# Causal softmax maxima taken per block of 128 keys, with some chunks copied by ScalarE and folded on GpSimd

### What does this kernel compute?

```python
qkv = x @ W_qkv.T                                   # x: 4 x 1024 x 128
scores = einsum('bhqd,bhkd->bhqk', q, k) * scale - slopes * (pos_k - pos_q)
scores = where(pos_k > pos_q, finfo.min, scores)    # causal
out = einsum('bhqk,bhkd->bhqd', softmax(scores), v) @ W_o.T
# then: layer norms, a ternary network, a gated scan, a network with a
# shared expert and one of 8 experts chosen per token
```

### What does the change do?

The scores for the maxima are cut otherwise: the 144 causal blocks of 128 x 128 of an iteration fill 36 full chunks of four blocks (28 off the diagonal, 8 on it, taken in pairs), and VectorE writes one maximum per block into a table, which a reduction joins. Consecutive chunks alternate between the two partition halves. The masks of a diagonal chunk are made ahead of its products by two matmuls of 256 columns. Four of the 36 chunks are copied by ScalarE into SBUF; GpSimd folds each pair of copies from 512 to 128 columns in six operations, and VectorE takes the rest. The join comes at the end of step 6 and the transposition at the end of step 8 (before: 3 and 5), and the chunks of the second iteration that are made before the first exponential are 15 (before: 26). In the projection, unrolled, VectorE subtracts from PSUM, ScalarE makes the middle part in place of a full copy, and the subtraction of the low part moves from GpSimd to VectorE. The splits of the later weights lie at later steps, and two orders in the token layers change. The diff, cut to its core:

```diff
+WIDTHS = (GROUP // 2, GROUP // 4)
+FOLD_OPS = 3 * len(WIDTHS)
...
+DIAGONAL_COLUMNS = (0, 3, 4, 7)
+SPANS = [((1, 0, 1), (3, 0, 3)), ((2, 0, 2), (6, 4, 2)), ((4, 0, 4),), ((5, 0, 4),), ((5, 4, 1), (7, 4, 3)), ((6, 0, 4),), ((7, 0, 4),)]
+SPAN_PLACES = (39, None, 16, 48, 55, 24, 59)
...
+        if kind == "D":
+            found.append(next(diagonal))
+        else:
+            found.append(next((plain if kind == "L" else copied)[half]))
+            half = 1 - half
...
-MAX_JOIN, TURN_MAX = TURN_OUT[1] + 1, TURN_OUT[1] + 3
+MAX_JOIN, TURN_MAX = TURN_OUT[0], TURN_OUT[0] + 2
+STEP_PATTERN = ("LLL", "DDL", "CLL", "DDC", "LLL", "LLL", "LLL", "LLL", "LLL", "DDL", "DDC", "LLC")
+FOLD_STEPS = {11: [(0, 0)], 0: [(0, 1), (0, 2)], 1: [(0, 3), (0, 4)], 2: [(0, 5)],
+              3: [(1, 0)], 4: [(1, 1), (1, 2)], 5: [(1, 3), (1, 4), (1, 5)]}
+TAKE_STEPS, FIRST_TAKES = {4: 0, 6: 1}, {16: 0, 26: 1}
+STEP_ORDER = [(MAX_JOIN + 1 + k) % NSTEPS for k in range(NSTEPS)]
+FIRST_PATTERN = "CLLCLLCLLC" + "DDLLLL" * 4 + "LL"
+CHUNK_LIST, FIRST_LIST = max_chunks("".join(STEP_PATTERN[s] for s in STEP_ORDER)), max_chunks(FIRST_PATTERN)
+NCHUNKS, RING_BANKS, FOLDS = len(CHUNK_LIST), 3, 2
...
+class Chunk:
+    def __init__(self, i, r):
+        table = CHUNK_LIST if i else FIRST_LIST
+        self.kind, head, which = table[r]
+        self.copied, self.half = self.kind == "C", head % 2
+        self.head, self.which = head, which
+        heads = (head, head + 2) if self.kind == "D" else (head,)
+        spans = ((which, which, 1), (which + 1, which + 1, 1)) if self.kind == "D" else SPANS[which]
+        self.pieces = [(j,) + span for j in heads for span in spans]
+        self.made = NCHUNKS * i + r
+        self.copy = 4 * i + sum(chunk[0] == "C" for chunk in table[:r])
+    def maxima(self, table):
+        at = self.half * 2 + self.head // 2
+        if self.kind == "D":
+            h = self.which // 2
+            return table[:, at:at + 2, h:h + 5:4, DIAGONAL_COLUMNS[h]]
+        first = SPAN_PLACES[self.which]
+        if first is None:
+            return table[:, at, 1:4:2, 4:6]
+        return table[:, at, :, :].rearrange("p r c -> p (r c)")[:, first:first + 4].rearrange("p (x y) -> p x y", x=2)
+class Fold:
+    def __init__(self, i, m):
+        self.number = 2 * i + m
+        self.slot, self.side = m, m
+    def maxima(self, table):
+        table = table[:, :, :, :].rearrange("p (a h) r c -> p h a (r c)", a=2)
+        return table[:, self.side, :, SPAN_PLACES[-1]:SPAN_PLACES[-1] + 4]
...
-    later = (r[:, None] < q[None, :]).astype(np.float32)
+    later = (r[:, None] < r[None, :]).astype(np.float32)
     later[HALF - 1] = 1.0
-    one = np.stack([first, second, later], 1)
+    one = np.concatenate([first, second] + [later] * QUAD, 1)
...
-            def body(t, i, u, c):
-                for which in range(2):
-                    _, mid, low = (part[:, u, which, p, c * GROUP:(c + 1) * GROUP] for p in range(PARTS))
-                    pool.wait_ge(rested, 4 * t + 2 * which + 2)
-                    pool.tensor_tensor(low, rest[c][:, which, :], mid, ALU.subtract).then_inc(split, 1)
-            groups(pool, body)
...
+            def high(t, u, c, which):
+                act.wait_ge(projected, 3 * t + which + 1)
+                act.activation(parts_of(u, c, which)[0], ps[:, c, which, :], ACT.Copy, scale=SCALE[which]).then_inc(high_made, 1)
+            def mid(t, u, c, which):
+                act.wait_ge(rested, 2 * t + which + 1)
+                act.activation(parts_of(u, c, which)[1], rest[c][:, which, :], ACT.Copy).then_inc(mid_made, 1)
+            for t, u, c in PIECES:
+                if c == 0 and t >= 2 * CHUNKS:
+                    act.wait_ge(parts_out[u], OUTS)
+                high(t, u, c, 0)
+                high(t, u, c, 1)
+                mid(t, u, c, 0)
+                act.wait_ge(projected, 3 * t + 3)
                 act.activation(
-                    n.values[:, bass.ds(t * GROUP_TILES, GROUP_TILES), :]
+                    n.values[:, t * GROUP_TILES:(t + 1) * GROUP_TILES, :]
                     .rearrange("p t (h c) -> p t h c", h=HEADS)[:, :, :, 0:HDIM],
                     ps[:, c, 2, :].rearrange("p (t h c) -> p t h c", t=GROUP_TILES, h=HEADS),
-                    ACT.Copy).then_inc(copied, 1)
-            groups(act, body)
+                    ACT.Copy).then_inc(values_made, 1)
+                mid(t, u, c, 1)
...
+            def left(t, u, c, which):
+                dve.wait_ge(high_made, 2 * t + which + 1)
+                dve.scalar_tensor_tensor(rest[c][:, which, :], ps[:, c, which, :], SCALE[which], parts_of(u, c, which)[0],
+                                         ALU.mult, ALU.subtract).then_inc(rested, 1)
+            def low(t, u, c, which):
+                dve.wait_ge(mid_made, 2 * t + which + 1)
+                dve.tensor_tensor(parts_of(u, c, which)[2], rest[c][:, which, :], parts_of(u, c, which)[1],
+                                  ALU.subtract).then_inc(split, 1)
+            for t, u, c in PIECES:
+                left(t, u, c, 0)
+                if t:
+                    low(*PIECES[t - 1], 1)
+                left(t, u, c, 1)
+                low(t, u, c, 0)
+            low(*PIECES[-1], 1)
...
+            def fold(i, m, op):
+                if beyond(i):
+                    return
+                pair = Fold(i, m)
+                width = WIDTHS[op // 3]
+                one, two = (folds[:, pair.slot, :, at:at + width] for at in (0, width))
+                over = above[:, :, 0:width]
+                if op == 0:
+                    pool.wait_ge(ring_copied, 2 * pair.number + 2)
+                wait_alone(pool, pool_passed, folded, FOLD_OPS * pair.number + op)
+                if op % 3 == 0:
+                    pool.tensor_tensor(over, one, two, ALU.subtract).then_inc(folded, 1)
+                elif op % 3 == 1:
+                    pool.tensor_scalar(over, over, HIGHEST, 0.0, ALU.min, ALU.max).then_inc(folded, 1)
+                else:
+                    pool.tensor_tensor(one, over, two, ALU.add).then_inc(folded, 1)
...
+                    for m, op in FOLD_STEPS.get(s, ()):
+                        fold(i + (1 if s <= MAX_JOIN else 2), m, op)
...
+            def span_products(i, u, r):
+                chunk, first = Chunk(i, r), 0
+                bank = take_bank("chunk", i, r)
+                for j, qb, kb, count in chunk.pieces:
+                    last = pe.matmul(bank[:, first:first + count * P], q_rows[u][row(chunk.half, 0, MAX_ROWS), j // 2, qb * P:(qb + 1) * P],
+                                     k_rows[u][row(chunk.half, 0, MAX_ROWS), j // 2, kb * P:(kb + count) * P], start=True, stop=True)
+                    first += count * P
+                last.then_inc(max_scored, 1)
+                lane[0] = chunk.half
+            def diagonal_products(i, u, r):
+                chunks = [Chunk(i, r + a) for a in range(2)]
+                banks = [take_bank("chunk", i, r + a) for a in range(2)]
+                for h in range(2):
+                    for chunk, bank in zip(chunks, banks):
+                        rows64 = row(chunk.half, 0, HALF)
+                        blocks = bank.rearrange("p (m k) -> p m k", k=P)[:, :, h * HALF:(h + 1) * HALF]
+                        pe.matmul(blocks, mask[rows64, h * P:(h + 1) * P], mask[rows64, 2 * P:2 * P + QUAD * HALF].rearrange("p (m k) -> p m k", k=HALF),
+                                  start=h == 0, stop=False)
+                for m in range(QUAD):
+                    for chunk, bank in zip(chunks, banks):
+                        j, qb, kb, _ = chunk.pieces[m]
+                        last = pe.matmul(bank[:, m * P:(m + 1) * P], q_rows[u][row(chunk.half, 0, MAX_ROWS), j // 2, qb * P:(qb + 1) * P],
+                                         k_rows[u][row(chunk.half, 0, MAX_ROWS), j // 2, kb * P:(kb + 1) * P], start=False, stop=m == QUAD - 1)
+                        if m == QUAD - 1:
+                            last.then_inc(max_scored, 1)
+                lane[0] = chunks[1].half
...
+            def copy_chunk(i, r):
+                if beyond(i) or not Chunk(i, r).copied:
+                    return
+                chunk = Chunk(i, r)
+                pair, second = chunk.copy // 2, chunk.copy % 2
+                act.wait_ge(max_scored, chunk.made + 1)
+                if not second and pair >= FOLDS:
+                    act.wait_ge(fold_taken, pair - FOLDS + 1)
+                act.activation(folds[:, pair % FOLDS, chunk.half, :], ps_ring[:, ring.bank["chunk", i, r], :], ACT.Copy).then_inc(ring_copied, 1)
+            rows.wait_parts(act)
+            for r in range(NCHUNKS):
+                copy_chunk(0, r)
+            for r in range(EARLY_CHUNKS):
+                copy_chunk(1, r)
 
             def body(i, u):
                 for s in range(NSTEPS):
@@ -713,32 +820,43 @@
                             copy_out(i - 1, 1)
```

(135 more changed lines are left out.)

167 lines of the change are left out of this document (61 added, 106 removed).

### Where does the old version spend its time?

The page is one execution under the profiler, slowest core; times in us unless marked ns, Lnnn a source line. Parts: engine busy times, 40 slices in busy tenths (PEclk is TensorE's granted clock), DMA queues, the critical chain, the costliest instruction groups (busy, mean ns, idle before and its releaser), DMA issues. The chain is left out here.

```text
span 1085.2 us, 21264 instructions
## 1 busy us (share of the span) xinstructions
PE 930.1 (86%) x6922; PEld 577.8 (53%) x6923; DVE 823.7 (76%) x2174; ACT 554.3 (51%) x861; POOL 313.2 (29%) x446
## 2 busy tenths in 40 slices
PE   6599999999999999985679988989899856689993
PEld 3333333333343333322457877878778745468882
DVE  5898999999999999967457878677787464367674
ACT  4306667767777777774444443434535411344441
POOL 5401222222222222242321523234232221232224
PEclk9658999999999999998799999999999986699997
DMA  4620000001011110044200000000000001312210
GB/s 162 224 74 19 32 32 32 32 32 33 33 35 36 33 33 22 3 135 170 83 1 10 31 1 30 1 29 29 1 20 1 20 20 58 128 43 66 63 44 29
DMA packets 30863, 51.08 MB, mean 47 GB/s; under 512 B 7576, under 2 KB 20376, under 8 KB 30384
## 3 DMA queue, kind: packets, MB, share of 16 engines
q1 hardware_dynamic: 27952, 43.04, 12.3%
q0 software_dynamic: 2816, 6.84, 1.8%
HBM read 34.36 MB, written 15.23 MB: 46 GB/s over the span
## 5 line engine op out<-in xcount | busy, mean ns | idle before, releaser
L710 ACT ACTIVATE probs<-ps_score 128x1024 f32<-128x1024 f32 (+3 forms) x384 | 289.9, 813 | 162.5 <-PE ps_score L627 161.4
L732 DVE TENSOR_REDUCE row_max<-ps_ring 128x1 f32<-128x512 f32 (+2 forms) x448 | 265.1, 643 | 29.3 <-PE ps_ring L606 16.9
L606 PE MATMUL ps_ring<-k_rows,q_rows 62*128 62x512 bf16 (+3 forms) x768 | 211.9, 349 | 24.8 <-DVE row_max L732 10.5
L585 POOL TENSOR_SCALAR_AFFINE_SELECT probs<-probs 128x256 f32<-128x256 f32 x256 | 106.5, 423 | 341.5 <-ACT probs L710 338.8
L606 PEld LDWEIGHTS ps_ring<-k_rows,q_rows 62*128 62x128 bf16 x768 | 64.5, 95 | 187.7 <-DVE row_max L732 109.0
L644 PE MATMUL ps_out<-probs,v_quad 128*16 128x512 f32 (+3 forms) x1536 | 162.7, 496 | 1.0 <-ACT out_rows L699 0.7
L627 PE MATMUL ps_score<-q_rows,k_rows 64*128 64x512 bf16 (+3 forms) x768 | 146.4, 331 | 9.0 <-ACT probs L710 8.4
L732 DVE TENSOR_REDUCE row_max_late<-ps_ring 128x2 f32<-128x256 f32 (+2 forms) x192 | 104.9, 594 | 4.5 <-PE ps_ring L612 2.8
L1101 PE MATMUL ps_pair<-x_t,upper_parts 128*128 128x512 f32 x288 | 95.8, 428 | 6.4 <-DVE x_t L1348 3.7
L612 PE MATMUL ps_ring<-mask 64*128 64x64 bf16 x1024 | 96.1, 196 | 0.0
L612 PEld LDWEIGHTS ps_ring<-mask 64*128 64x128 bf16 x1024 | 81.8, 100 | 26.2 <-issue 5.9
(11 more groups left out here) (184 smaller groups left out, 1566.4 us busy)
## 6 DMA issues: line engine op xcount, KB each, us to landing
qk_parts<-probs SPq DMA_DIRECT2D x8, 768.0 KB, 5.8
expert_rows<-slots SPq DMA_DIRECT2D x40, 128.5 KB, 2.1
sb_e<-in_e SPq DMA_DIRECT2D x2, 2048.0 KB, 10.6
q_rows<-qk_parts SPq DMA_DIRECT2D x32, 96.0 KB
k_rows<-qk_parts SPq DMA_DIRECT2D x32, 96.0 KB
q_rows<-qk_parts SPq DMA_DIRECT2D x32, 64.0 KB
k_rows<-qk_parts SPq DMA_DIRECT2D x32, 64.0 KB
x_g<-in_x SPq DMA_DIRECT2D x8, 256.0 KB, 3.3
```

Of the source, the lines that this page charges most:

```text
L585: pool.affine_select(out=tile, in_=tile, compare_op=ALU.is_ge, fill=0.0, base=0, pattern=[[0, 2], [1, P]], channel_multiplier=-1).then_inc ...
L606: last = pe.matmul(out, q_rows[u][row(a, 0, MAX_ROWS), pair, qb * P:(qb + 1) * P], k_rows[u][row(a, 0, MAX_ROWS), pair, k0:k0 + nk], start ...
L710: act.activation(probs[:, s % (LAG + 1), 2 * pair:2 * pair + 2, span(s):GROUP], ps_score[:, 2 * pair:2 * pair + 2, span(s):GROUP], ACT.Exp ...
L732: dve.tensor_reduce(out, ps_ring[:, place[1], 0:len(heads) * nk].rearrange("p (m k) -> p m k", k=nk), axis=AX.X, op=ALU.max).then_inc(ring ...
```

### How fast was the old version?

| | before |
|---|---|
| median of 3 runs | 1088.57 us (1087.64 to 1092.24) |
| profiled execution | 1086.95 us, span 1085.2 us |
| busy over the span | PE 930.1 (86%), DVE 823.7 (76%), ACT 554.3 (51%), POOL 313.2 (29%) |
| 50 to 80 us (maxima ahead of the first exponential) | PE 28.2, DVE 29.2, ACT 0.0 of 30, granted PE clock 0.50 |
| 120 to 460 us (13 iterations of attention) | PE 323.75, DVE 310.24, ACT 243.46, POOL 88.78 of 340, granted PE clock 1.00 |
| 540 to 1085 us (token layers and experts) | PE 455.7, DVE 366.4 of 545 |

### What was predicted before the run?

The prediction took VectorE's reductions to set the pace, with TensorE close behind. Gains of 14 us in the iterations, 9 in the start and 4 in the projection summed to 27 us, so 1062 us, between 1045 and 1081.

### Did it help?

The edit cost 1.9% of the run time.

The changed kernel takes 1109.21 us (median, 1108.21 to 1113.91) against 1090.4 us before (four executions of each, run side by side; the table above has three of the old kernel): a ratio of 1.0186 with a 95% interval of 1.0159 to 1.0214. It is 1.9% slower, where 2.4% faster was predicted. The profiled execution has a span of 1108.1 us, 22.9 us more than before.

What follows compares the result with a forecast made beforehand.

Steps and rivals of the forecast that it cites:

- The pace: Attention iteration: VectorE's reductions set the pace, TensorE close behind; 1.6 us less VectorE work, net about 1 us per iteration.
- TensorE's relief: Attention iteration: TensorE drops 48 of 64 mask matmuls, 2 to 3 us, and alternating halves overlap more.
- The copies: Attention iteration: ScalarE gains four copies of 605 ns, 2.4 us on 18.7, which was said to fit.
- The folds: Attention iteration: GpSimd gains 12 operations, some 10 us on 6.8, said to fit though ahead of the causal zeroes.
- The shift, made later: End of step 8: about 6 us to the next iteration, covered by three short steps; 0.6 us stall allowed per iteration.
- the way to a slower kernel: Attention: late shift waits 2 to 3 us per iteration, folds delay causal zeroes; about 1100 us; chance of slower 0.08.
- The start: Ahead of the first exponential: 45 reductions replace 66 half-clock chunks, some 13 us less, about 4 taken back; 9 us counted.
- the projection: Projection: loses VectorE casts of 1.26 us and the GpSimd subtractions, a gain of about 4 us.
- The token orders: Token layers: the two changed orders were counted as nothing.

### Why was the prediction wrong?

The main cause: four of the 36 score chunks of each iteration were moved from VectorE to ScalarE, and this cost more than it gave. Without those copies and their folds, and with all the rest of the change, the kernel took 1079.8 us, a ratio to before of 0.9925 instead of 1.0186, 2.6% less than the changed kernel. An attention iteration took 25.93 us instead of 27.38 (before: 26.45). Of the 32.4 us between those two traces, 17.6 lie in the iterations, 7.1 in the start, where the first copy stood behind a wait (below), and 7.7 in the later stages, unexplained.

- The pace: VectorE's reductions were said to set it, so that 1.6 us less of them shortens the iteration. The work was sized about right: VectorE's busy time per iteration went from 24.1 to 22.9 us. The failing step is that its time was taken for the iteration's. Its idle time went from 2.3 to 4.5 us. TensorE fills three banks in a fixed order, and VectorE and ScalarE empty them; where one of the two returned a bank late, TensorE stopped and the next reduction started late (0.56 us in the moment looked at). TensorE's relief, 2 to 3 us of mask products, came to about 0.6 us of busy time per iteration (25.2 to 24.6).
- The copies: ScalarE was said to gain 2.4 us on 18.7 per iteration, "which fits". This is the step that turned the pace the wrong way. The copies took 0.62 us each, as assumed, and ScalarE was 77% busy. But two of the four copies of an iteration stood behind the next step's exponential, whose scores were not made: a chunk ready at 228.6 us was copied from 230.7 us on, while ScalarE idled 1.0 us of that time. With each copy put right behind the last exponential of its own step, and nothing else changed, an iteration took 26.28 us and the kernel 1092.1. So 1.10 of the excess of 1.45 us over the kernel without copies is their place in the queue, with the late folds that follow from it. Most of this came by way of the folds: with the copies in the old place and the folds not waited for, an iteration took 26.58 us, 0.80 less, which leaves about 0.3 for the banks held too long. The other 0.35 us remained with the better place, and no run takes them apart. The Trainium skill, "TensorE: Matmul & The Clock Gate", section "Architectural detail: the array is 16× 32×32, not 1× 128×128", says that ScalarE's and VectorE's queues are strictly first in, first out. The trace agrees: ScalarE idled 1.01 us with a ready copy queued behind a blocked exponential.
- The folds: some 10 us more on GpSimd, "which also fits". As load it did: it came to about 9.5 us per iteration, and with the fold results written aside and not waited for the iteration took 26.58 us, exactly as without folds. But VectorE waited 0.7 us per iteration for the second fold, just ahead of the join, and this wait cost 0.8 us per iteration. The Trainium skill, "SBUF — State Buffer", section "SBUF: two separate sides", confines the contention of VectorE with GpSimd to VectorE operations in a two-port mode or with two SBUF inputs. The reductions read PSUM, and the trace agrees: their mean is 685 ns with GpSimd busy 205 of 340 us and 683 ns with 91.
- The shift, made later: 0.6 us of stall per iteration was allowed for, and 2 to 3 us was the way to a slower kernel. It cost nothing in the iteration looked at: in place at about 247.2 us, needed at 248.3, and no such wait is listed between 120 and 460 us. The forecast's way to a slower kernel, about 1100 us, was this late shift together with folds that hold up the causal zeroes. That number came near the measured one for the wrong reason: the folds held up the zeroes in no way that cost time either, as the iteration took 26.58 us with the folds made but not waited for and 26.58 us without them.
- The start: 9 us were to be gained ahead of the first exponential, and 4 us in the projection. The maxima did begin 2.8 us earlier. Then TensorE waited 7.4 us for the first copy, which stood behind ScalarE's wait for the stores of the q and k parts. With that wait behind the copies the kernel took 1102.2 us, 0.6% less, and the second iteration began 7.5 us earlier. The wait had stood ahead of the exponentials in the kernel before too, where it held up nothing else; the change put the first copies behind it, and this was not read out of the diff. The two terms were also too large without it: in that run the first exponential came at 77.2 us against 83.5 before, a gain of 6.3 us where 13 were forecast. The maxima of the first iteration took no less time than before (25.6 us against 24.0), and VectorE waited 0.6 us at a time for the products of diagonal chunks there, at a granted clock of 0.50.
- The token orders were counted as nothing. Behind the last iteration's copy of v the trace grew by 10.0 us. With the old orders the kernel took 1105.8 us, 0.3% less, and the two intervals of the ratio to before overlap (1.0115 to 1.0197, 1.0159 to 1.0214), while kernels with identical token layers differed by up to 7.6 us there, and executions of the kernel before by 11.5 us in all. This part is not explained.

The rest of the change was a gain, as expected in direction: full chunks, one maximum per block, fewer mask products and alternating halves together gave 0.52 us per iteration over the old kernel. Which of them gave it was not taken apart.

### What carries over to other kernels?

Before work goes to an engine with idle time, look at what stands ahead of it in that engine's queue and what that waits for: here, a ready 0.6 us copy waited 2.1 us and held one of three banks. Place it in a gap that the timeline shows, and count the time until the shared buffer is free, not the busy time. When a diff adds work to a queue, list every wait that stands ahead of it there; the one ahead of the first copies stopped TensorE for 7.4 us.

### What did the runs show of the hardware?

- Reductions of 512 PSUM columns had the same mean whether they wrote one value (682 ns, the kernel before) or four (683 ns, the kernel without copies), and their busy time over their number was 0.62 to 0.64 us.
- With GpSimd at rest, the subtraction that writes the third bfloat16 part took VectorE 682 ns; before, VectorE's cast of the same width took 1262 ns beside a busy GpSimd. Both operation and neighbour changed, so this does not tell which made the difference.
- The same token-layer code took 608.4 to 616.0 us from one kernel to another, a spread of 1.2%, one traced execution each; eight executions of the kernel before spread from 1083.6 to 1095.0 us as a whole, with granted clocks of 0.929 and 0.915 at the two ends. A difference of that size in an untouched stage should not be put down to the change.
